# A gated attention-like and feed-forward block on one core: the skip term's sum over heads as two fp32r products instead of one fp32 product

## The chip, the cores and the metric

The kernel runs on one core of a Trainium2 chip. The metric is the device time of one execution in microseconds. A comparison of this kernel can tell about 2% from no change.

## What is computed

The reference takes `x` and `ctx` of shape (16, 128, 256). The 128 rows are 16 groups of 8 heads.

```python
def _L0_xattn_ref(v, k, bias, x1, x2, num_heads):
    ...
    kv = vr[:, :, :, None, :] * x2r[:, :, None, :, :]
    y = irfft(rfft(kv, n=fft_size) * k_f[None, :, None, None, :], n=fft_size)[..., :L]
    y = y + kv * skip                       # skip = bias per row of v
    out = jnp.einsum('bhijl,bhil->bhjl', y, x1r)
    return out.reshape(B, D, L)
...
x = x + tanh(g_xattn[0]) * _L0_xattn_ref(_layernorm(x), k, fside_S2_0, ctx_2048, ctx_2048, 8)
x = x + tanh(g_ffn[0]) * _L0_ffn_ref(_layernorm(x), ...)   # silu(x Wg) * (x Wu), then Wd, inner width 704
```

The part `kv * skip` of the einsum is, for each output head j, `x2[j] * sum over i of (bias[i] * v[i] * x1[i])`. So it needs one sum over the 8 heads of a batch, and then a product with `c`. That sum is the skip term's "sum over heads".

## The kernel before

The kernel cuts the 128 rows by group into 16 tiles of 128 partitions (16 batches by 8 heads) and 256 columns, and runs over steps k = 0 to 18. All engines follow one order that is written out by hand, with semaphores between them; every engine works its own list strictly in that order, so a wait holds up all that stands behind it. In step k the attention part of tile k is made in three waves: `scores(k, w)` on TensorE (L966) fills `g_ps`; VectorE masks three quarters of it with the Toeplitz kernel (`mask_most`, L781); ScalarE copies the last quarter (`take_quarter`, L548) and GpSimd masks it (`mask_quarter`, L388). `scores` of the next wave waits for both `mask_most` and `take_quarter` of the wave before. `mix(k - 1)` (L989, fp32) multiplies the masked tile by `cT_wide` into the left half of `out_ps`.

The skip term of tile h takes five operations: `times_bias` on ScalarE (L520, `vb`), `skip_terms` on GpSimd (L371, `vbc = vb * c`), `sum_skip` on TensorE (L1016, one fp32 product of the 0/1 matrix `same_b` with `vbc`, into the right half of `out_ps`), `skip_product` on VectorE (L796, times tanh and `c`), `add_skip` on GpSimd (L379, `xs = x + skip`). `residual1` (L807) adds `xs` to the mixed tile. `vbc` of tile k + 1 is made in step k, its sum in step k + 1. In an even step `sum_skip(k)` stands between the first and the second score wave, in an odd step between the second and the third.

The feed-forward part works on pairs of tiles, in fp32r high and low parts with three products each (L945 to L947): units 0 to 3 in an odd step, units 4 and 5 and the down product in the even one, its last piece in the next. Each unit's result goes ScalarE `silu` (L583), VectorE `times_up` (L822), and, from the second pair on, `h_high` (L604) and `h_low` (L394). The first pair's down product is in plain fp32 (L1057). Steps 0 to 3 are written out singly (EARLY = 3); from step 4 on a loop writes them, with one form for even steps and one for odd. GpSimd has no idle place between `mask_quarter(k, 1)` and `v_low(k + 2)` in an even step; what follows from `v_low` is `inverse_std2(k)` (L348), `normalize2(k)` (L564), `times_bias(k + 2)` and then `take_quarter(k + 1, 0)`.

In the trace one fp32 product is two MATMUL records; an fp32r product is one.

## Time and profile before

| what | value |
|---|---|
| median of 3 runs | 222.77 us (221.93 to 225.03) |
| the profiled execution's own time | 222.93 us |
| its span, first to last instruction | 221.0 us |
| TensorE busy | 201.1 us (91%) |
| TensorE weight loads | 161.9 us (73%) |
| VectorE busy | 166.9 us (76%) |
| GpSimd busy | 163.4 us (74%) |
| ScalarE busy | 134.3 us (61%) |
| mean granted TensorE clock | 0.961 |
| sum over heads (L1016) | 16 products, 32 records |

Busy time is the time in which an engine has an instruction of its own running; matmuls overlap, so the distance between starts tells what one costs in a stream. The span is 1.9 us shorter than the execution's time, and that rest lies before the first and after the last instruction.

### The profile page before, as it was taken

How to read it: one execution, taken by the hardware profiler on the slowest of the kernel's cores; microseconds unless marked ns; L12 is line 12 of the kernel's file. 1: busy time of each engine (PE TensorE's matmuls, PEld its weight loads, DVE VectorE, ACT ScalarE, POOL GpSimd, SP SyncE). 2: the span in 40 equal slices, each digit the busy share in tenths (PEclk: the TensorE clock that was granted, in tenths of full speed). 3: DMA queues.
4: the chain of work that ended last, by engine and by line, in shares of the span. 5: the costliest groups of instructions: out<-in, count | busy, mean ns of one | idle time of the engine just before them, and what ended most of it. 6: DMA issues, size and time to landing. Idle time of an engine off the chain costs nothing.

```text
span 221.0 us, 6425 instructions
## 1 busy us (share of the span) xinstructions
PE 201.1 (91%) x2438; PEld 161.9 (73%) x2438; DVE 166.9 (76%) x307; ACT 134.3 (61%) x292; POOL 163.4 (74%) x202
## 2 busy tenths in 40 slices
PE   7556776979999999999999999999999999998994
PEld 7433443676968788696969697878878796978983
DVE  6886898899978878878788777977987778734231
ACT  3567565658665875668664967387648644454350
POOL 7786797997967799769986897789796965633240
PEclk9955899799999999999999999999999999999999
DMA  5879839153526051705262243511240101000101
GB/s 135 290 224 351 263 116 342 38 191 98 165 92 199 28 184 57 260 5 169 71 201 86 81 159 112 180 64 59 84 134 8 66 3 49 3 0 3 47 0 47
DMA packets 22213, 25.77 MB, mean 117 GB/s; under 512 B 2664, under 2 KB 18088, under 8 KB 22056
## 3 DMA queue, kind: packets, MB, share of 16 engines
q1 hardware_dynamic: 21616, 24.85, 34.3%
q10 hardware_dynamic: 568, 0.53, 0.7%
q8 instruction: 19, 0.31, 0.6%
q14 instruction: 10, 0.08, 0.1%
HBM read 10.69 MB, written 2.10 MB: 58 GB/s over the span
## 4 chain that ended last, share of the span: by engine, by line
PE 81%; DVE 13%; issue 1%; ACT 1%; DMA 1%; SPq 1%; POOL 0%; DVEq 0%; POOLq 0%
PE out_ps L989 20%; PE unit_ps L945 15%; PE unit_ps L947 13%; PE unit_ps L946 13%; PE g_ps L966 11%; DVE A L781 7%; PE out_ps L1016 4%; PE turn_ps L1002 3%; PE unit_ps L1057 2%; DVE h L822 1%; DMA v_stk<-v_sp 1%; ACT gate L583 1%; DVE wgu_lo L841 1%; DVE of_head L848 1%; SPq L280 1%
## 5 line engine op out<-in xcount | busy, mean ns | idle before, releaser
L781 DVE TENSOR_TENSOR A<-g_ps,ins 128x1536 f32<-128x1536 f32 x48 | 84.3, 1757 | 16.9 <-PE g_ps L966 16.0
L388 POOL TENSOR_TENSOR A<-Gs,ins 128x512 f32<-128x512 f32 x48 | 62.9, 1310 | 17.0 <-ACT Gs L548 16.8
L945 PE MATMUL unit_ps<-xT_hi,wgu_hi 128*128 128x256 f32 x176 | 52.1, 296 | 2.1 <-DVE wgu_lo L841 1.1
L989 PE MATMUL out_ps<-A,cT_wide 128*32 128x128 f32 (+1 forms) x1024 | 50.4, 339 | 0.0
L946 PE MATMUL unit_ps<-xT_lo,wgu_hi 128*128 128x256 f32 x176 | 49.3, 280 | 0.0
L947 PE MATMUL unit_ps<-xT_hi,wgu_lo 128*128 128x256 f32 x176 | 49.3, 280 | 0.0
L394 POOL TENSOR_TENSOR h_lo<-h,h_hi 128x256 fp32r<-128x256 f32 x42 | 30.9, 739 | 23.0 <-ACT h_hi L604 23.0
L548 ACT ACTIVATE Gs<-g_ps 128x512 f32<-128x512 f32 x48 | 28.5, 593 | 21.1 <-PE g_ps L966 20.0
L989 PEld LDWEIGHTS out_ps<-A,cT_wide 128*32 128x32 f32 x1024 | 28.8, 112 | 15.2 <-issue 4.5
L966 PE MATMUL g_ps<-c_stk,v_stk 32*128 32x128 f32 (+1 forms) x512 | 28.8, 322 | 11.8 <-DVE A L781 9.1
L966 PEld LDWEIGHTS g_ps<-c_stk,v_stk 32*128 32x128 f32 x512 | 19.6, 197 | 24.5 <-DVE A L781 11.4
L822 DVE SCALAR_TENSOR_TENSOR h<-unit_ps,scal,gate 128x256 f32<-128x256 f32 (+1 forms) x48 | 23.2, 482 | 18.6 <-ACT gate L583 18.3
L945 PEld LDWEIGHTS unit_ps<-xT_hi,wgu_hi 128*128 128x128 f32 x176 | 33.1, 188 | 4.1 <-DVE wgu_lo L841 1.3
L583 ACT ACTIVATE gate<-unit_ps,scal 128x256 f32<-128x256 f32 (+1 forms) x48 | 22.6, 472 | 19.3 <-PE unit_ps L947 18.6
L946 PEld LDWEIGHTS unit_ps<-xT_lo,wgu_hi 128*128 128x128 f32 x176 | 33.2, 188 | 0.0
L947 PEld LDWEIGHTS unit_ps<-xT_hi,wgu_lo 128*128 128x128 f32 x176 | 33.1, 188 | 0.0
L945 PE MATMUL unit_ps<-wd_hi,h_hi 128*128 128x256 f32 x84 | 24.5, 292 | 1.1 <-DVE h L822 1.1
L947 PE MATMUL unit_ps<-wd_hi,h_lo 128*128 128x256 f32 x84 | 23.7, 282 | 0.0
L946 PE MATMUL unit_ps<-wd_lo,h_hi 128*128 128x256 f32 x84 | 23.7, 282 | 0.0
L604 ACT ACTIVATE h_hi<-h 128x256 fp32r<-128x256 f32 x42 | 17.4, 413 | 9.8 <-DVE h L822 9.7
L362 POOL TENSOR_TENSOR v_sp<-v,v_sp 128x256 fp32r<-128x256 f32 x16 | 12.2, 765 | 7.7 <-ACT v_sp L511 7.7
L945 PEld LDWEIGHTS unit_ps<-wd_hi,h_hi 128*128 128x128 f32 x84 | 15.9, 189 | 2.4 <-DVE h L822 1.7
(70 smaller groups left out, 295.0 us busy)
## 6 DMA issues: line engine op xcount, KB each, us to landing
ins<-packed SPq DMA_DIRECT2D x29, 256.0 KB, 3.6
c_stk<-c_sp SPq DMA_DIRECT2D x48, 128.0 KB, 2.3
v_stk<-v_sp SPq DMA_DIRECT2D x48, 128.0 KB, 2.1
out<-res SPq DMA_DIRECT2D x16, 128.0 KB, 2.8
wgu<-gate_up SPq DMA_DIRECT2D x1, 1408.0 KB, 7.1
wd<-down SPq DMA_DIRECT2D x1, 640.0 KB, 4.8
ins<-packed ACTq DMA_DIRECT2D x2, 256.0 KB, 5.4
ins<-packed SPq DMA_DIRECT2D x2, 128.0 KB, 2.6
```

The source lines that it names most:

```text
L388: nc.gpsimd.tensor_tensor(by_batch(A[:, a_slot(h, w), RG - 1, :], w), by_batch(Gs[:, w, :], w), T(h, w).unsqueeze(1).broadcast_to([P, n, B ...
L394: nc.gpsimd.tensor_tensor(h_lo[:, u, :], h_all[:, u, :], h_hi[:, u, :].bitcast(F32), ALU.subtract).then_inc(h_lo_ready, 1)
L548: nc.scalar.activation(Gs[:, w, :], g_ps[:, RG - 1, :], ACT.Copy).then_inc(quarter_out, 1)
L583: nc.scalar.activation(gate[lo:P, u % 2, :], unit_ps[0:rows, u % 2, 0:TOK], ACT.Silu, scale=scal[0:rows, GS + u:GS + u + 1]).then_inc(silu ...
L604: nc.scalar.activation(h_hi[:, u, :], h_all[:, u, :], ACT.Copy).then_inc(h_hi_ready, 1)
L781: nc.vector.tensor_tensor(by_batch(A[:, a_slot(h, w), 0:RG - 1, :].rearrange("p r n -> p (r n)"), w), by_batch(g_ps[:, 0:RG - 1, :].rearra ...
L822: nc.vector.scalar_tensor_tensor(out=h_all[lo:P, u, :], in0=unit_ps[lo:P, u % 2, at:at + TOK], scalar=scal[lo:P, US + u:US + u + 1], in1=g ...
L945: nc.tensor.matmul(dest, w_hi, a_hi, start=first, stop=False)
L946: nc.tensor.matmul(dest, w_hi, a_lo, start=False, stop=False)
L947: return nc.tensor.matmul(dest, w_lo, a_hi, start=False, stop=last)
L966: last = nc.tensor.matmul(g_ps[:, rg, n * width:(n + 1) * width], v_stk[rows, h % DEEP, bq, m], c_stk[rows, h % DEEP, bq, l], start=True, ...
L989: last = nc.tensor.matmul(out_ps[rg * QUAD:(rg + 1) * QUAD, mb * P:L], w_at, A[:, a_slot(h, w), rg, n * width:(n + 1) * width], start=((mb ...
```

## The change

From tile 4 on (`has_split_sum(h)`: EARLY < h < H, twelve tiles) the sum over heads is made of two fp32r products that accumulate: `same_b` with `vbc_hi` and `same_b` with `vbc_lo`. `vbc_hi` is a rounding copy of `vbc` on ScalarE (`skip_high`), `vbc_lo = vbc - vbc_hi` a subtraction on GpSimd (`skip_low`). Both have one buffer, and `skip_high(h)` waits until the sum of tile h - 1 is done. `skip_high(k + 1)` stands in an even step behind `spread_cT(k)` and in an odd step behind `take_quarter(k, 2)`; `skip_low(k + 1)` stands in an even step behind `c_low` and in an odd step behind `mask_quarter(k, 2)`; for tile 4 both are in step 3. Besides, `add_skip` writes `x + skip` into `skip` itself instead of `xs`, without its wait on `x1_ready`; the buffer's next writer, `skip_product`, waits on `x1_ready` instead of `xs_ready`. `same_b` is held in fp32r.

```diff
--- before.py
+++ after.py
@@ -93,6 +93,16 @@
     return k - 5 if k % 2 == 1 and 0 <= k - 5 < H else None
 
 
+def has_split_sum(h):
+
+    return EARLY < h < H
+
+
+def split_sums(h):
+
+    return h - EARLY
+
+
 def a_slot(h, w):
 
     return h % 2 if w == 0 else w + 1
@@ -115,7 +125,6 @@
             return ctx.enter_context(nc.semaphore(name))
 
         ins = sb("ins", [P, SLOTS, 4 * L])
-        xs = sb("xs", [P, 2, L])
         x1 = sb("x1", [P, XSLOTS, L])
         stats = sb("stats", [P, 2, 6])
         mv = sb("mv", [P, 2, 2])
@@ -133,6 +142,8 @@
         Gs = sb("Gs", [P, WAVES, BANK])
         vb = sb("vb", [P, 2, L])
         vbc = sb("vbc", [P, 2, L])
+        vbc_hi = sb("vbc_hi", [P, L], F32R)
+        vbc_lo = sb("vbc_lo", [P, L], F32R)
         skip = sb("skip", [P, 2, L])
         xn = sb("xn", [P, 2, L])
         xT_hi = sb("xT_hi", [P, 2, KC, TOK], F32R)
@@ -153,7 +164,7 @@
         wd = sb("wd", [P, NU, L])
         ident = sb("ident", [P, P])
         members = sb("members", [P, RG * BQ])
-        same_b = sb("same_b", [P, P])
+        same_b = sb("same_b", [P, P], F32R)
         bias_heads = sb("bias_heads", [NH, H, PACK - BIAS])
         of_head = sb("of_head", [NH, P])
         bias_all = sb("bias_all", [P, H])
@@ -187,6 +198,7 @@
         c_hi_ready, c_lo_ready, cT_ready = sem("c_hi_ready"), sem("c_lo_ready"), sem("cT_ready")
         vb_ready, vbc_ready, skip_done, skip_ready, xs_ready = (
             sem("vb_ready"), sem("vbc_ready"), sem("skip_done"), sem("skip_ready"), sem("xs_ready"))
+        vbc_hi_ready, vbc_lo_ready = sem("vbc_hi_ready"), sem("vbc_lo_ready")
         g_done, most_masked, quarter_out, quarter_masked = (
             sem("g_done"), sem("most_masked"), sem("quarter_out"), sem("quarter_masked"))
         mix_done, x1_ready = sem("mix_done"), sem("x1_ready")
@@ -370,13 +382,19 @@
                     pool.wait_ge(skip_done, h - 1)
                 nc.gpsimd.tensor_tensor(vbc[:, h % 2, :], vb[:, h % 2, :], c_row(h), ALU.mult).then_inc(vbc_ready, 1)
 
+            def skip_low(h):
+                if not has_split_sum(h):
+                    return
+                pool.wait_ge(vbc_hi_ready, split_sums(h))
+                nc.gpsimd.tensor_tensor(vbc_lo[:, :], vbc[:, h % 2, :], vbc_hi[:, :].bitcast(F32), ALU.subtract
+                                        ).then_inc(vbc_lo_ready, 1)
+
             def add_skip(h):
                 if not is_tile(h):
                     return
+
                 pool.wait_ge(skip_ready, h + 1)
-                if h >= 2:
-                    pool.wait_ge(x1_ready, h - 1)
-                nc.gpsimd.tensor_tensor(xs[:, h % 2, :], x_row(h), skip[:, h % 2, :], ALU.add).then_inc(xs_ready, 1)
+                nc.gpsimd.tensor_tensor(skip[:, h % 2, :], x_row(h), skip[:, h % 2, :], ALU.add).then_inc(xs_ready, 1)
 
             def mask_quarter(h, w):
                 if not is_tile(h):
@@ -443,6 +461,7 @@
             scale_down(1)
             mask_quarter(3, 2)
             add_skip(3)
+            skip_low(4)
             scale_down(2)
             c_low(5)
             scale_down(3)
@@ -467,9 +486,12 @@
                     h_low(b, 3)
                 if b is not None:
                     c_low(upcoming(k))
+                    skip_low(k + 1)
                 else:
                     skip_terms(k + 1)
                 mask_quarter(k, 2)
+                if b is None:
+                    skip_low(k + 1)
                 if has_split_down(b):
                     h_low(b, 4)
                 if a is not None:
@@ -518,6 +540,13 @@
                 if h >= 2:
                     act.wait_ge(vbc_ready, h - 1)
                 nc.scalar.activation(vb[:, h % 2, :], v[:, h % 2, :], ACT.Copy, scale=bias(h)).then_inc(vb_ready, 1)
+
+            def skip_high(h):
+                if not has_split_sum(h):
+                    return
+                act.wait_ge(vbc_ready, h + 1)
+                act.wait_ge(skip_done, h)
+                nc.scalar.activation(vbc_hi[:, :], vbc[:, h % 2, :], ACT.Copy).then_inc(vbc_hi_ready, 1)
 
             def c_high(h):
                 if not is_tile(h):
@@ -673,6 +702,7 @@
             c_high(5)
             gate_up_high(4)
             silu(0, 1)
+            skip_high(4)
             silu(0, 2)
             center1(5)
             normalize1(5)
@@ -692,6 +722,7 @@
                     take_quarter(k, 1)
                     times_bias(upcoming(k - 1))
                     spread_cT(k)
+                    skip_high(k + 1)
                     xT_high(k - 2)
                     c_high(upcoming(k))
                     silu(b, 4)
@@ -719,6 +750,7 @@
                         down_high(1)
                         down_high(2)
                     take_quarter(k, 2)
+                    skip_high(k + 1)
                     if a is not None:
                         silu(a, 0)
                         h_high(a, 0)
@@ -790,7 +822,7 @@
                 if h >= 1:
                     dve.wait_ge(mix_done, h)
                 if h >= 2:
-                    dve.wait_ge(xs_ready, h - 1)
+                    dve.wait_ge(x1_ready, h - 1)
                 if h == 0:
                     dve.wait_ge(tanh_ready, 1)
                 nc.vector.scalar_tensor_tensor(out=skip[:, h % 2, :], in0=out_ps[:, L:2 * L], scalar=tanh_g[:, 0:1],
@@ -805,7 +837,7 @@
                 if h >= XSLOTS:
                     dve.wait_ge(res_ready, h - XSLOTS + 1)
                 nc.vector.scalar_tensor_tensor(out=x1[:, h % XSLOTS, :], in0=out_ps[:, 0:L], scalar=tanh_g[:, 0:1],
-                                               in1=xs[:, h % 2, :], op0=ALU.mult, op1=ALU.add).then_inc(x1_ready, 1)
+                                               in1=skip[:, h % 2, :], op0=ALU.mult, op1=ALU.add).then_inc(x1_ready, 1)
 
             def xT_low(h):
                 if not is_tile(h):
@@ -1007,14 +1039,21 @@
                 if not is_tile(h):
                     return
                 pe.wait_ge(vbc_ready, h + 1)
+                if has_split_sum(h):
+                    pe.wait_ge(vbc_lo_ready, split_sums(h))
                 if h == 0:
                     pe.wait_ge(same_b_ready, 1)
                 else:
                     pe.wait_ge(skip_ready, h)
                 if h >= 2:
                     pe.wait_ge(x1_ready, h - 1)
-                nc.tensor.matmul(out_ps[:, L:2 * L], same_b[:, :], vbc[:, h % 2, :], start=True, stop=True
-                                 ).then_inc(skip_done, 1)
+                if has_split_sum(h):
+                    nc.tensor.matmul(out_ps[:, L:2 * L], same_b[:, :], vbc_hi[:, :], start=True, stop=False)
+                    last = nc.tensor.matmul(out_ps[:, L:2 * L], same_b[:, :], vbc_lo[:, :], start=False, stop=True)
+                else:
+                    last = nc.tensor.matmul(out_ps[:, L:2 * L], same_b[:, :].bitcast(F32),
+                                            vbc[:, h % 2, :], start=True, stop=True)
+                last.then_inc(skip_done, 1)
 
             def gate_up_chunk(dest, pair, at, w):
                 for c in range(KC):
```

TensorE around the sum of tile 4 (step 4), before, and then now. `g_ps` is the score wave, `out_ps<-A` the mix.

```order
L966 MATMUL g_ps<-c_stk,v_stk 128x256 x7
L1016 MATMUL out_ps<-vbc,same_b 128x256 [waits x1_ready,skip_ready,vbc_ready]
L989 MATMUL out_ps<-A,cT_wide 32x256 [waits skip_ready,quarter_masked,x1_ready,most_masked,cT_ready]
L989 MATMUL out_ps<-A,cT_wide 32x256 x11
L966 MATMUL g_ps<-c_stk,v_stk 128x256 [waits quarter_out,most_masked]
```

```order
L998 MATMUL g_ps<-c_stk,v_stk 128x256 x7
L1051 MATMUL out_ps<-vbc_hi,same_b 128x256 [waits skip_ready,x1_ready,vbc_lo_ready,vbc_ready]
L1052 MATMUL out_ps<-vbc_lo,same_b 128x256
L1021 MATMUL out_ps<-A,cT_wide 32x256 [waits skip_ready,quarter_masked,x1_ready,most_masked,cT_ready]
L1021 MATMUL out_ps<-A,cT_wide 32x256 x11
L998 MATMUL g_ps<-c_stk,v_stk 128x256 [waits quarter_out,most_masked]
```

One fp32 product became two fp32r products, with one more semaphore to wait on.

ScalarE in step 4, before and then now. `Gs` is `take_quarter(4, 1)`, `vb` is `times_bias(5)`, `cT_wide` is `spread_cT(4)`, `xT_hi` is `xT_high(2)`, `gate` is `silu(0, 4)`.

```order
L548 ACTIVATE Gs<-g_ps 128x512 [waits quarter_masked,g_done]
L520 ACTIVATE vb<-v,bias_all 128x256 [waits vbc_ready]
L539 ACTIVATE cT_wide<-ins 128x32x8 [waits mix_done,rest_loaded4]
L573 ACTIVATE xT_hi<-turn_ps 128x2x128 [waits xT_done]
L528 ACTIVATE c_sp<-ins 128x256 [waits c_stacked0,xc_loaded0]
L583 ACTIVATE gate<-unit_ps,scal 128x256 [waits h_ready,unit_done]
```

```order
L577 ACTIVATE Gs<-g_ps 128x512 [waits quarter_masked,g_done]
L542 ACTIVATE vb<-v,bias_all 128x256 [waits vbc_ready]
L568 ACTIVATE cT_wide<-ins 128x32x8 [waits mix_done,rest_loaded4]
L549 ACTIVATE vbc_hi<-vbc 128x256 [waits skip_done,vbc_ready]
L602 ACTIVATE xT_hi<-turn_ps 128x2x128 [waits xT_done]
L557 ACTIVATE c_sp<-ins 128x256 [waits c_stacked0,xc_loaded0]
L612 ACTIVATE gate<-unit_ps,scal 128x256 [waits h_ready,unit_done]
```

The copy `vbc_hi` of tile 5 stands ahead of `xT_hi`, `c_sp` and `gate`, and it waits on `vbc_ready`, which GpSimd gives.

GpSimd from the end of step 3 to the `vbc` of tile 5 in step 4, before and then now. `xs` is `add_skip(3)`, the `wd` are `scale_down(2)` to `scale_down(5)`, the first `rstd` is `inverse_std1(5)`, `A` is `mask_quarter(4, 0)`.

```order
L379 TENSOR_TENSOR xs<-ins,skip 128x256 [waits x1_ready,skip_ready]
L400 TENSOR_TENSOR wd<-wd,wd_s 128x256
L355 TENSOR_TENSOR c_sp<-ins,c_sp 128x256 [waits c_hi_ready]
L400 TENSOR_TENSOR wd<-wd,wd_s 128x256
L341 TENSOR_TENSOR rstd<-var_eps,minus_half 128x1 [waits moments1_ready]
L362 TENSOR_TENSOR v_sp<-v,v_sp 128x256 [waits v_hi_ready]
L348 TENSOR_TENSOR rstd<-var_eps,minus_half 128x1 [waits moments2_ready]
L400 TENSOR_TENSOR wd<-wd,wd_s 128x256
L388 TENSOR_TENSOR A<-Gs,ins 128x512 [waits rest_loaded4,quarter_out]
L400 TENSOR_TENSOR wd<-wd,wd_s 128x256
L371 TENSOR_TENSOR vbc<-vb,ins 128x256 [waits skip_done,vb_ready]
```

```order
L397 TENSOR_TENSOR skip<-ins,skip 128x256 [waits skip_ready]
L389 TENSOR_TENSOR vbc_lo<-vbc,vbc_hi 128x256 [waits vbc_hi_ready]
L418 TENSOR_TENSOR wd<-wd,wd_s 128x256
L367 TENSOR_TENSOR c_sp<-ins,c_sp 128x256 [waits c_hi_ready]
L418 TENSOR_TENSOR wd<-wd,wd_s 128x256
L353 TENSOR_TENSOR rstd<-var_eps,minus_half 128x1 [waits moments1_ready]
L374 TENSOR_TENSOR v_sp<-v,v_sp 128x256 [waits v_hi_ready]
L360 TENSOR_TENSOR rstd<-var_eps,minus_half 128x1 [waits moments2_ready]
L418 TENSOR_TENSOR wd<-wd,wd_s 128x256
L406 TENSOR_TENSOR A<-Gs,ins 128x512 [waits rest_loaded4,quarter_out]
L418 TENSOR_TENSOR wd<-wd,wd_s 128x256
L383 TENSOR_TENSOR vbc<-vb,ins 128x256 [waits skip_done,vb_ready]
```

One subtraction, `vbc_lo` of tile 4, came in at the second place; all else keeps its order.

GpSimd in an even step of the loop (step 8), from `h_low(b, 3)` to `inverse_std1(10)`, before and then now.

```order
L394 TENSOR_TENSOR h_lo<-h,h_hi 128x256 [waits h_hi_ready]
L355 TENSOR_TENSOR c_sp<-ins,c_sp 128x256 [waits c_hi_ready]
L388 TENSOR_TENSOR A<-Gs,ins 128x512 [waits quarter_out]
L394 TENSOR_TENSOR h_lo<-h,h_hi 128x256 [waits h_hi_ready]
L341 TENSOR_TENSOR rstd<-var_eps,minus_half 128x1 [waits moments1_ready]
```

```order
L412 TENSOR_TENSOR h_lo<-h,h_hi 128x256 [waits h_hi_ready]
L367 TENSOR_TENSOR c_sp<-ins,c_sp 128x256 [waits c_hi_ready]
L389 TENSOR_TENSOR vbc_lo<-vbc,vbc_hi 128x256 [waits vbc_hi_ready]
L406 TENSOR_TENSOR A<-Gs,ins 128x512 [waits quarter_out]
L412 TENSOR_TENSOR h_lo<-h,h_hi 128x256 [waits h_hi_ready]
L353 TENSOR_TENSOR rstd<-var_eps,minus_half 128x1 [waits moments1_ready]
```

Here `vbc_lo` of tile 9 came in between `c_sp` and `A`, which is `mask_quarter(8, 2)`.

## Rows read from the trace of the kernel before

**Rows 1.** The page's shares of the chain that ended last, by line.

```profile
PE out_ps L989 20%; PE unit_ps L945 15%; PE unit_ps L947 13%; PE unit_ps L946 13%; PE g_ps L966 11%; DVE A L781 7%; PE out_ps L1016 4%; PE turn_ps L1002 3%; PE unit_ps L1057 2%; DVE h L822 1%; DMA v_stk<-v_sp 1%; ACT gate L583 1%; DVE wgu_lo L841 1%; DVE of_head L848 1%; SPq L280 1%
```

**Rows 2.** Windows, steps 8 and 9: us, then PE, PEld, DVE, ACT, POOL busy, clock.

```profile
99.31:122.85 23.54, 23.54 (x306) 19.11 (x306) 19.17 (x36) 16.06 (x36) 19.62 (x24) 1.00 0.38 124
```

**Rows 3.** Timeline, step 8: start us, us, engine, line, op, count, [idle before].

```profile
99.24 0.51 PE L966 MATMUL g_ps<-c_stk,v_stk 32*128 32x256 f32 x8
...
99.67 0.70 PE L1016 MATMUL out_ps<-vbc,same_b 128*128 128x256 f32 x2
...
99.80 1.76 DVE L781 TENSOR_TENSOR A<-g_ps,ins 128x1536 f32<-128x1536 f32 x1 [0.62 <-PE g_ps L966]
...
100.30 1.50 PE L989 MATMUL out_ps<-A,cT_wide 128*32 128x256 f32 x24
...
101.73 0.39 PE L966 MATMUL g_ps<-c_stk,v_stk 32*128 32x256 f32 x4
```

**Rows 4.** Timeline, TensorE: six fp32r products, then the next fp32 one.

```profile
87.37 0.39 PE L945 MATMUL unit_ps<-wd_hi,h_hi 128*128 128x256 f32 x1
...
88.28 0.42 PE L989 MATMUL out_ps<-A,cT_wide 128*32 128x256 f32 x4
```

**Rows 5.** Timeline, step 2: two score waves, TensorE idle before both.

```profile
28.58 0.51 PE L966 MATMUL g_ps<-c_stk,v_stk 32*128 32x256 f32 x8 [2.07 <-DVE A L781]
...
30.95 0.39 PE L966 MATMUL g_ps<-c_stk,v_stk 32*128 32x256 f32 x4 [0.42 <-DVE A L781]
```

**Rows 6.** Timeline, step 9: second and third score wave.

```profile
113.65 0.51 PE L966 MATMUL g_ps<-c_stk,v_stk 32*128 32x256 f32 x8
...
114.21 1.76 DVE L781 TENSOR_TENSOR A<-g_ps,ins 128x1536 f32<-128x1536 f32 x1 [0.73 <-PE g_ps L966]
...
116.16 0.33 PE L966 MATMUL g_ps<-c_stk,v_stk 32*128 32x128 f32 x4
```

**Rows 7.** Timeline, GpSimd from step 3 to step 4.

```profile
49.56 0.73 POOL L400 TENSOR_TENSOR wd<-wd,wd_s 128x256 f32<-128x256 f32 x1
...
50.26 0.54 POOL L341 TENSOR_TENSOR rstd<-var_eps,minus_half 128x1 f32<-128x1 f32 x1
...
53.83 2.00 POOL L388 TENSOR_TENSOR A<-Gs,ins 128x512 f32<-128x512 f32 x1
...
56.49 0.73 POOL L371 TENSOR_TENSOR vbc<-vb,ins 128x256 f32<-128x256 f32 x1
```

**Rows 8.** Timeline, ScalarE, VectorE and TensorE around step 4.

```profile
50.89 0.51 ACT L502 ACTIVATE v<-v,rstd 128x256 f32<-128x256 f32 x1 [0.47 <-POOL rstd L341]
...
52.12 0.59 ACT L548 ACTIVATE Gs<-g_ps 128x512 f32<-128x512 f32 x1
...
55.52 0.39 ACT L573 ACTIVATE xT_hi<-turn_ps 128x256 fp32r<-128x256 f32 x1 [0.21 <-PE turn_ps L1002]
...
56.93 0.47 ACT L583 ACTIVATE gate<-unit_ps,scal 128x256 f32<-128x256 f32 x1 [0.72 <-PE unit_ps L947]
...
58.24 0.38 PE L1057 MATMUL unit_ps<-wd,h 128*128 128x256 f32 x1
```

**Rows 9.** Timeline, GpSimd in step 8.

```profile
103.37 0.73 POOL L371 TENSOR_TENSOR vbc<-vb,ins 128x256 f32<-128x256 f32 x1 [0.18 <-ACT vb L520]
...
106.79 1.28 POOL L388 TENSOR_TENSOR A<-Gs,ins 128x512 f32<-128x512 f32 x1
...
108.72 0.56 POOL L341 TENSOR_TENSOR rstd<-var_eps,minus_half 128x1 f32<-128x1 f32 x1
```

**Rows 10.** Timeline, ScalarE from step 8 to step 9.

```profile
109.37 0.51 ACT L502 ACTIVATE v<-v,rstd 128x256 f32<-128x256 f32 x1 [0.89 <-POOL rstd L341]
...
111.74 0.51 ACT L564 ACTIVATE xn<-xn,rstd 128x256 f32<-128x256 f32 x1 [0.50 <-POOL rstd L348]
...
112.56 0.58 ACT L548 ACTIVATE Gs<-g_ps 128x512 f32<-128x512 f32 x1
```

**Rows 11.** The same view of a stretch of step 3, clock 0.79.

```profile
39.00:44.00 5.00, 4.94 (x63) 3.77 (x64) 4.14 (x11) 3.20 (x8) 4.74 (x6) 0.79 0.10 35
```

## The prediction, made before the changed kernel ran

> **What bounds the kernel now.** I read the chain of waits first. TensorE has most of it, and the product to be changed, L1016, has 4% [rows 1]; 4% of 221 us is 9 us for fourteen sums that stand in the chain, about 0.63 us each. Then the windows by stretch: in steps 8 and 9, which repeat as steps 10 to 13, TensorE is busy for 23.54 of 23.54 us, VectorE 19.17, ScalarE 16.06, GpSimd 19.62 [rows 2]. So each microsecond taken off TensorE's list is won, as long as nobody else comes last. Whether somebody does is read from the timeline, wait by wait, and that is where this change is decided: TensorE is only just the last.
>
> **What a sum costs TensorE.** The fp32 sum starts at 99.67 and the mix behind it at 100.30 [rows 3]: 0.63 us. Six fp32r products of the same shape (128x128 by 256), also between a score wave and fp32 work, take from 87.37 to 88.28, 0.91 us [rows 4]. Neighbours within them start 0.12 us apart (six times 0.12 is 0.71, and 0.20 is the changeover). Two of them and the changeover are 0.44 us. The gain for TensorE alone is 0.19 us a sum, and 12 x 0.19 = 2.3 us.
>
> The Trainium skill, "FP8 and Floating Point Precision", section Matmul Precision, says that a true fp32 product is four passes through the array; with the spacing of N/2.4 + 2.5 ns from its page "TensorE: Matmul & The Clock Gate" (Part 2) four passes become two of 109 ns, and the gain would be 0.22 us a sum, 2.6 us in all. The rows give 0.19; the trace nearly agrees.
>
> **How much of it VectorE lets through.** A score wave waits for the mask of the wave before. In step 2 TensorE stood idle before both waves of [rows 5], so their distance, 30.95 - 28.58 = 2.37 us, is the shortest that VectorE allows. In step 8 the distance with the sum between them is 101.73 - 99.24 = 2.49 [rows 3]. TensorE could make it 2.30, VectorE stops it at 2.37: the gain is 0.12, not 0.19. In step 9 the sum lies between waves two and three, 116.16 - 113.65 = 2.51 [rows 6], and 2.38 remains (0.56 from the wave to the mask, 1.76 mask, 0.06 to the wave): 0.13. All twelve sums stand in such a gap. So at most 6 x 0.12 + 6 x 0.13 = 1.5 us can be won.
>
> **Step 4 loses it again.** Two additions meet there.
> - GpSimd works through the end of step 3 without a pause: `scale_down` 49.56, `inverse_std1(5)` 50.26, 0.70 apart [rows 7]. `vbc_lo(4)` stands ahead of them and costs one such place, +0.70. ScalarE waited 0.47 us for that `rstd` [rows 8], so `normalize1(5)` goes from 50.89 to 51.59 and `take_quarter(4, 0)` from 52.12 to 52.82. GpSimd stays 0.70 late up to `vbc(5)`: 57.19 instead of 56.49 [rows 7], end 57.92.
> - ScalarE now has `vbc_hi(5)` ahead of `xT_hi`, `c_sp` and `silu(0, 4)`, and it waits for `vbc(5)`. So ScalarE, which did `xT_hi` at 55.52 [rows 8], stands until 57.98. Then come the copy, `xT_hi`, `c_sp` and `silu`: about 0.30 + 0.28 + 0.41 us between their starts, so `silu(0, 4)` starts at 58.97 instead of 56.93 [rows 8].
>
> From the start of `silu` it is 1.04 us to the point where TensorE may start the down product (`gate` 0.47, `times_up` 0.48 by its group's mean, 0.04 to 0.05 for each handover). That makes 60.0 instead of 58.24 [rows 8]: **+1.75 us**. Step 4's own gain of 0.12 lies ahead of this wait and is lost in it, as is the delay of `take_quarter(4, 0)`. Bounds: if GpSimd were not late, `vbc(5)` would end at 57.22, and the wait would be 1.05. Below that it needs `vbc(5)` earlier than before, which one thing can give: `mask_quarter(4, 0)` took 2.00 us there [rows 7] against a mean of 1.31 of its kind, because VectorE split weights at the same time. If the shift takes it out of that overlap, up to 0.7 us comes back, again 1.05. On the other side another stretched subtraction of up to 0.5 gives 2.25. I take 1.75, the value by unchanged durations.
>
> **The even steps 6, 8, 10, 12.** ScalarE's copy costs nothing here: in step 8 `vbc(9)` runs 103.37 to 104.10 [rows 9], when ScalarE is about done with `spread_cT`; `xT_hi` comes 0.4 us later and its users have over 0.4 us. GpSimd's subtraction isn't free. It comes between `c_sp` and `mask_quarter(8, 2)`, at 106.79 [rows 9], with 0.1 us of slack there: that mask and all behind it move by 0.60 us. `inverse_std1(10)` moves from 108.72 to 109.32; ScalarE waits for it (`v`, idle 0.89, [rows 10]), GpSimd's `v_low` waits for ScalarE, ScalarE's `xn` for GpSimd (idle 0.50, [rows 10]), and `take_quarter(9, 0)` stands two places behind, at 112.56. It moves to 113.16 and ends at 113.74; the second score wave of step 9, which waits for it, can start at 113.80. It started at 113.65 [rows 6] and would come at 113.53 with step 8's gain. So this pair of steps loses 0.15 instead of winning 0.12, then wins 0.13 in the odd half: about 0. I take 0 for each of the four pairs; by hops read to some 0.05 us it lies between +0.15 and -0.25 (the subtraction hidden). I also rest on the `h_lo` pieces of the down product: GpSimd delivers them 0.6 us later, and they seem to keep about 0.2 us.
>
> **The rest.** Step 5 wins 0.13. In step 14 no tile is prepared for later, so GpSimd has room: steps 14 and 15 win 0.12 + 0.13. In the odd steps `skip_high` and `skip_low` stand ahead of ScalarE's and GpSimd's waits for the next unit of the feed-forward part, which hide them; without that cover they would cost what the even steps' ones do, up to 0.3 us a step. `add_skip` in place costs and saves nothing: the same shape on the same engine, and the dropped waits were long met. The cast of `same_b` happens once.
>
> **The sum.** +1.75 (step 4) - 0.13 (step 5) + 4 x 0 (steps 6 to 13) - 0.25 (steps 14, 15) = +1.4 us on the profiled execution's own 222.93 us (span 221.0 and 1.9 around it): 224.3. That execution lies 0.16 above the median shown, so against 222.77 it is 224.1. I forecast **224.2 us**, within 2%.
>
> **Rivals.**
> - **The subtraction is hidden in the even steps**, step 4 stalls as said: 222.93 + 1.75 - (1.5 - 0.12) = 223.3. For it: my hops are small differences; in steps 6 and 7 the chain seems looser. Against it: GpSimd has no gap there. Chance 0.2.
> - **No stall in step 4, VectorE lets through what is said above**: 222.93 - 1.5 = 221.4; with the four pairs still at 0 it is 222.4. It needs `vbc(5)` ready by 56, and against that stand two rows of GpSimd. Chance 0.14.
> - **Everything TensorE saves is won**: 222.93 - 2.3 = 220.6 by the rows. Against: the 2.37 us of [rows 5]. By the rule of four passes from the Trainium skill it would be 220.3. Chance 0.03.
> - **Slower: the clock falls behind the stall in step 4.** TensorE's clock was granted at 0.79 in 39.0 to 44.0 [rows 11], a mix of the levels 2.4 and 1.2 GHz, after idle times of some 2 us like the one of [rows 5]. A stall of 1.5 us at 58.5 could do the same, and 5 us at 0.79 cost 1.1 us; 7 us cost 1.5. That gives 225.4 to 225.8. It decides from a stall near 2 us on. Against: a stall at the lower bound is only half as long as the idle times ahead of that fall. Chance 0.1.
> - **It does not do what it says**: each fp32r product costs a changeover of its own and nothing is saved; then the gains above vanish and 224.7 remains. Against: [rows 4]. Chance 0.03.
>
> **How the numbers follow.** My own case has the remaining 0.5, with 223.3 to 225.0 by the bounds of the stall (1.05 to 2.25) and of the pairs. The range 221.8 to 225.6 takes in the first rival and most of the clock case. What a measurement can tell from no change is about 2%, 218.3 to 227.2. Faster than that nothing here can reach but by chance, 0.01; slower needs the clock case and the pairs on the bad side together, 0.03; within 2%, 0.96.
>
> **What would show it.** In the profile after: `vbc_hi` records of 0.4 us on ScalarE, and in step 4 one with an idle time of 1 to 2 us before it, released by GpSimd's `vbc`; TensorE idle before the first L1057-type product, put down to VectorE's `h`; the steps 8 to 13 at 23.5 us a pair, with a short idle of TensorE before the second wave of the odd step, and waves next to a sum 2.37 to 2.38 us apart; sums that take 0.44 us. The prediction is wrong if step 4 has no such idle, if the pairs take 23.3 us, or if `h_lo` comes after TensorE in the down product, which would make the pairs longer than before.

## The result

| | before | changed |
|---|---|---|
| median of 15 runs each | 222.43 us (221.71 to 225.03) | 223.8 us (222.86 to 226.26) |
| ratio, 95% interval | | 1.0065 [1.0037, 1.0093] |
| profiled execution's span | 221.0 us | 221.8 us |

The change makes the kernel 1.4 us slower, well within 2% and clear of zero. The page of the kernel before has this chain, and the page of the changed kernel these engine totals and this chain:

```profile
PE 81%; DVE 13%; issue 1%; ACT 1%; DMA 1%; SPq 1%; POOL 0%; DVEq 0%; POOLq 0%
```

```profile
PE 199.1 (90%) x2438; PEld 161.6 (73%) x2438; DVE 166.0 (75%) x307; ACT 137.4 (62%) x304; POOL 171.5 (77%) x214
...
PE 58%; POOL 16%; DVE 13%; ACT 4%; issue 4%; DMA 2%; SPq 1%; ACTq 0%; POOLq 0%; DVEq 0%
```

TensorE has 2.0 us less work, GpSimd has 8.1 us more and ScalarE 3.1. TensorE's share of the chain fell from 81% to 58%, and GpSimd, which had 0% of it, has 16%: another engine now comes last at several places.

**The starts of the score waves say where.** The starts are TensorE's first `g_ps` product of each wave, read from the timelines (L966 before, L998 after; the line shifts by a few in the experiments). Distances in us, from `scores(k, 0)` to `scores(k', 0)`; the last column runs from `scores(15, 0)` to the end of the span:

| kernel | step 4 | step 5 | 6 + 7 | 8 + 9 | 10 + 11 | 12 + 13 | step 14 | rest |
|---|---|---|---|---|---|---|---|---|
| before | 11.98 | 12.43 | 24.16 | 23.54 | 23.56 | 23.54 | 11.26 | 39.86 |
| changed | 13.35 | 12.31 | 24.10 | 23.66 | 23.68 | 23.67 | 11.14 | 39.74 |
| two products only | 11.85 | 12.30 | 24.00 | 23.30 | 23.31 | 23.29 | 11.14 | 39.74 |
| one product only | 11.85 | 12.32 | 24.01 | 23.30 | 23.30 | 23.30 | 11.14 | 39.77 |
| parts only | 13.36 | 12.47 | 24.23 | 23.80 | 23.80 | 23.80 | 11.26 | 39.81 |
| in place only | 11.98 | 12.45 | 24.14 | 23.56 | 23.55 | 23.54 | 11.26 | 39.84 |
| low part late | 13.38 | 12.31 | 24.00 | 23.30 | 23.28 | 23.31 | 11.14 | 39.72 |
| high part late in step 4 | 13.01 | 12.30 | 24.08 | 23.65 | 23.67 | 23.64 | 11.13 | 39.77 |
| the same, again | 12.35 | 12.30 | 24.09 | 23.66 | 23.67 | 23.67 | 11.13 | 39.79 |
| split from tile 6 | 11.98 | 12.45 | 24.10 | 23.69 | 23.67 | 23.67 | 11.14 | 39.70 |
| split from tile 5 | 13.01 | 12.31 | 24.09 | 23.66 | 23.64 | 23.64 | 11.13 | 39.74 |
| both late | 12.34 | 12.30 | 24.01 | 23.30 | 23.30 | 23.30 | 11.14 | 39.76 |
| both late, from tile 5 | 11.98 | 12.30 | 24.00 | 23.29 | 23.30 | 23.30 | 11.14 | 39.71 |

Changed minus before: +1.37 - 0.12 - 0.06 + 0.12 + 0.12 + 0.13 - 0.12 - 0.12 = +1.32 us, close to the 1.4 us of the medians. What lies ahead of `scores(4, 0)` differs from run to run (last section), so the spans of two profiles alone would mislead: they differ by only 0.8. Two of the profiled executions (one product only, 225.49 us, and in place only, 226.9 us) belong to a slower state, over 1.5% above the fastest of their kernel, and only their distances from `scores(4, 0)` on are used, which agree with those of fast executions.

**The sum itself.** TensorE in step 8 of the changed kernel, in the columns of [rows 3]:

```profile
99.91 0.51 PE L998 MATMUL g_ps<-c_stk,v_stk 32*128 32x256 f32 x8
...
100.34 0.38 PE L1051 MATMUL out_ps<-vbc_hi,same_b 128*128 128x256 f32 x1
...
100.56 0.28 PE L1052 MATMUL out_ps<-vbc_lo,same_b 128*128 128x256 f32 x1
...
100.77 1.50 PE L1021 MATMUL out_ps<-A,cT_wide 128*32 128x256 f32 x24
...
102.28 0.39 PE L998 MATMUL g_ps<-c_stk,v_stk 32*128 32x256 f32 x4
```

The two fp32r products take 0.43 us to the next start (100.34 to 100.77) where the fp32 one took 0.63 [rows 3]. The two waves are 2.37 us apart, down from 2.49, and not 2.30.

The Trainium skill, "FP8 and Floating Point Precision", section Matmul Precision, counts four passes for true fp32; an estimate from it, with the spacing from the Trainium skill, "TensorE: Matmul & The Clock Gate" (Part 2), is 0.22 us saved a sum. The trace nearly agrees: 0.20.

**Step 4.** All engines, the changed kernel, the rows that answer to [rows 7] and [rows 8]:

```profile
50.15 0.51 PE L998 MATMUL g_ps<-c_stk,v_stk 32*128 32x256 f32 x8
...
50.42 0.54 POOL L353 TENSOR_TENSOR rstd<-var_eps,minus_half 128x1 f32<-128x1 f32 x1
...
51.05 0.51 ACT L524 ACTIVATE v<-v,rstd 128x256 f32<-128x256 f32 x1 [1.16 <-POOL rstd L353]
...
52.27 0.59 ACT L577 ACTIVATE Gs<-g_ps 128x512 f32<-128x512 f32 x1
...
53.01 0.51 PE L998 MATMUL g_ps<-c_stk,v_stk 32*128 32x256 f32 x8 [0.49 <-ACT Gs L577]
...
54.33 1.30 POOL L406 TENSOR_TENSOR A<-Gs,ins 128x512 f32<-128x512 f32 x1
...
56.27 0.75 POOL L383 TENSOR_TENSOR vbc<-vb,ins 128x256 f32<-128x256 f32 x1
...
57.05 0.42 ACT L549 ACTIVATE vbc_hi<-vbc 128x256 fp32r<-128x256 f32 x1 [1.65 <-POOL vbc L383]
...
57.95 0.46 ACT L612 ACTIVATE gate<-unit_ps,scal 128x256 f32<-128x256 f32 x1
...
58.45 0.48 DVE L854 SCALAR_TENSOR_TENSOR h<-unit_ps,scal,gate 128x256 f32<-128x256 f32 x1 [0.25 <-ACT gate L612]
...
58.98 0.48 PE L1096 MATMUL unit_ps<-wd,h 128*128 128x256 f32 x1 [0.75 <-DVE h L854]
```

Before, `scores(4, 0)` stood here:

```profile
50.67 0.51 PE L966 MATMUL g_ps<-c_stk,v_stk 32*128 32x256 f32 x8
```

Counted from `scores(4, 0)`, `rstd` comes 0.68 us later than before. ScalarE's `v` and `Gs` follow it, and TensorE waits 0.49 us for `Gs` before the second wave. Then ScalarE stands 1.65 us for GpSimd's `vbc` ahead of the high part, and all behind it is late: `silu` at 57.95, `times_up` at 58.45, and TensorE starts the down product at 58.98 after 0.75 us of idle time. That is 8.83 us after `scores(4, 0)`; before, it was 7.57. The clock is full through it (columns as in [rows 2]; [rows 11] had 0.79 in step 3 before):

```profile
50.00:64.00 14.00, 12.76 (x149) 9.72 (x148) 11.53 (x22) 8.92 (x20) 11.75 (x15) 1.00 0.36 111
```

**The even steps from 8 on.** The changed kernel, the rows that answer to [rows 9], [rows 10] and [rows 6]:

```profile
108.06 1.29 POOL L406 TENSOR_TENSOR A<-Gs,ins 128x512 f32<-128x512 f32 x1
...
110.01 0.55 POOL L353 TENSOR_TENSOR rstd<-var_eps,minus_half 128x1 f32<-128x1 f32 x1
...
110.65 0.51 ACT L524 ACTIVATE v<-v,rstd 128x256 f32<-128x256 f32 x1 [1.62 <-POOL rstd L353]
...
113.03 0.51 ACT L593 ACTIVATE xn<-xn,rstd 128x256 f32<-128x256 f32 x1 [1.02 <-POOL rstd L360]
...
113.85 0.57 ACT L577 ACTIVATE Gs<-g_ps 128x512 f32<-128x512 f32 x1
...
114.56 0.51 PE L998 MATMUL g_ps<-c_stk,v_stk 32*128 32x256 f32 x8 [0.30 <-ACT Gs L577]
...
116.93 0.33 PE L998 MATMUL g_ps<-c_stk,v_stk 32*128 32x128 f32 x4
```

Counted from `scores(8, 0)` (99.91 here, 99.24 before), `mask_quarter(8, 2)` starts 0.60 us later than before, `rstd` 0.62, ScalarE's `v` 0.61, `xn` 0.62, `Gs` 0.62. TensorE waits 0.30 us for `Gs` before the second wave of step 9, which comes 14.65 us after `scores(8, 0)` instead of 14.41. The third wave follows in 2.37 us instead of 2.51. Over 74 to 200 us the waits of TensorE are these (engine, what waited, for whom: us in all, times, longest), in the changed kernel and then before. The wait for `Gs`, once in each of steps 9, 11 and 13, is new:

```profile
PE g_ps L998 <- ACT Gs L577: 0.9, 3, 0.3
PE unit_ps L977 <- DVE h L854: 0.8, 2, 0.5
```

```profile
PE unit_ps L945 <- DVE h L822: 0.7, 2, 0.4
```

### The profile page after: what moved, and what is told of

It reads as the page before. It is cut to its first block, busy times and chain, and to the rows that moved or that the text cites. A ratio compares the mean times of both kernels' runs of the same rounds, so it can differ in the third digit from the quotient of the medians.

```text
span 221.8 us, 6459 instructions
## 1 busy us (share of the span) xinstructions
PE 199.1 (90%) x2438; PEld 161.6 (73%) x2438; DVE 166.0 (75%) x307; ACT 137.4 (62%) x304; POOL 171.5 (77%) x214
## 4 chain that ended last, share of the span: by engine, by line
PE 58%; POOL 16%; DVE 13%; ACT 4%; issue 4%; DMA 2%; SPq 1%; ACTq 0%; POOLq 0%; DVEq 0%
PE out_ps L1021 13%; PE unit_ps L977 11%; PE unit_ps L979 10%; PE unit_ps L978 9%; PE g_ps L998 9%; DVE A L813 8%; POOL A L406 5%; POOL h_lo L412 3%; PE unit_ps L1096 3%; DMA ins<-packed 2%; ACT Gs L577 2%; DVE h L854 2%; POOL wd L418 2%; PE turn_ps L1034 1%; POOL v_sp L374 1%
## 5 line engine op out<-in xcount | busy, mean ns | idle before, releaser
L406 POOL TENSOR_TENSOR A<-Gs,ins 128x512 f32<-128x512 f32 x48 | 62.0, 1293 | 13.6 <-ACT Gs L577 13.6
L998 PE MATMUL g_ps<-c_stk,v_stk 32*128 32x128 f32 (+1 forms) x512 | 28.4, 318 | 13.8 <-DVE A L813 9.5
L998 PEld LDWEIGHTS g_ps<-c_stk,v_stk 32*128 32x128 f32 x512 | 19.5, 195 | 26.0 <-issue 11.9
```

The costliest lines, as they stand in the source:

```text
L406: nc.gpsimd.tensor_tensor(by_batch(A[:, a_slot(h, w), RG - 1, :], w), by_batch(Gs[:, w, :], w), T(h, w).unsqueeze(1).broadcast_to([P, n, B ...
L998: last = nc.tensor.matmul(g_ps[:, rg, n * width:(n + 1) * width], v_stk[rows, h % DEEP, bq, m], c_stk[rows, h % DEEP, bq, l], start=True, ...
```

## The experiments

The runs take the change apart: TensorE's saving and its cap (1, 2), the added work without the saving (3), `x` in place (4), and the places of the two added instructions (5 to 10). The rivals were that TensorE's saving counts in full, that the added instructions cost by being there, and that only one of the two mechanisms, ScalarE's wait in step 4 and GpSimd's subtraction in the even steps, exists. "Measured" gives the time as a ratio to the kernel before, run beside it, with its 95% interval. All these ratios lie within 2% of no change. "Pairs" are two steps, an even one and the odd one behind it, from step 8 to 13. Distances come from one profile of each kernel.

**1. TensorE's part alone.**

```diff
-                nc.tensor.matmul(out_ps[:, L:2 * L], same_b[:, :], vbc[:, h % 2, :], start=True, stop=True
...
+                if EARLY < h:
+                    nc.tensor.matmul(out_ps[:, L:2 * L], same_b[:, :], vbc_r[:, h % 2, :], start=True, stop=False)
+                    last = nc.tensor.matmul(out_ps[:, L:2 * L], same_b[:, :], vbc_r[:, h % 2, :], start=False, stop=True)
```

(`vbc_r` is written by `skip_terms` in fp32r from tile 4 on. The kernel leaves out the low part and counts the rounded `vbc` twice; `x` is added in place, as in the change.)

> The kernel before, with the sum of tiles 4 to 15 as two fp32r products of the same rounded vbc, which GpSimd's existing product writes; no high and low part is made (the low part is left out of the result), and x is added in place. So TensorE has the changed kernel's work and the other engines have their old work. My theory (VectorE's mask holds the next score wave 2.37 us behind the last): each gap with a sum shrinks by 0.12 to 0.13 us, not by 0.19; a pair of steps from step 8 on takes 23.29 us instead of 23.54, and the kernel 1.5 us less than before (ratio 0.993). Rival (all that TensorE saves is won): gaps shrink by 0.19, a pair takes 23.16, the kernel 2.3 us less (0.990).

Measured 0.9934 [0.9897, 0.9971], pairs of 23.30 us. The waves around the sum in step 8:

```profile
98.42 0.51 PE L965 MATMUL g_ps<-c_stk,v_stk 32*128 32x256 f32 x8
...
99.29 1.50 PE L988 MATMUL out_ps<-A,cT_wide 128*32 128x256 f32 x24
...
100.80 0.51 PE L965 MATMUL g_ps<-c_stk,v_stk 32*128 32x256 f32 x8
```

99.29 to 100.80 is 1.51, and the mix takes 1.43 when it isn't held up (100.30 to 101.73 in [rows 3]); in the 0.08 between TensorE stands behind the mask, and the distance is 2.38. The rival's 23.16 is excluded.

**2. One product instead of two.**

```diff
-                    nc.tensor.matmul(..., vbc_r[:, h % 2, :], start=True, stop=False)
-                    last = nc.tensor.matmul(..., vbc_r[:, h % 2, :], start=False, stop=True)
+                    last = nc.tensor.matmul(..., vbc_r[:, h % 2, :], start=True, stop=True)
```

(Against run 1. The low part is left out here too.)

> As the run with two fp32r products and no parts, but with a single fp32r product for the sum. My theory: TensorE's 0.12 us per tile more are not seen, since VectorE's mask already sets the distance of the two waves: a pair stays at 23.29 us and the kernel at 1.5 us less than before. Rival: another 0.12 us a tile is won, a pair takes 23.05 or less, the kernel 2.9 to 3.7 us less than before.

Measured 0.9926 [0.9884, 0.9968] and again pairs of 23.30, although the sum now takes 0.31 us (0.63, 0.43 and 0.31 for the three forms). The waves are still 2.37 us apart:

```profile
102.89 0.51 PE L965 MATMUL g_ps<-c_stk,v_stk 32*128 32x256 f32 x8
...
103.33 0.38 PE L1016 MATMUL out_ps<-vbc_r,same_b 128*128 128x256 f32 x1
...
103.44 1.76 DVE L780 TENSOR_TENSOR A<-g_ps,ins 128x1536 f32<-128x1536 f32 x1 [0.60 <-PE g_ps L965]
...
103.64 1.50 PE L988 MATMUL out_ps<-A,cT_wide 128*32 128x256 f32 x24
...
105.26 0.39 PE L965 MATMUL g_ps<-c_stk,v_stk 32*128 32x256 f32 x4
```

Over a quarter less of the sum's time brings nothing. The mask ends at 105.20, and the wave follows at 105.26. So VectorE's mask sets the distance.

**3. The parts without the gain.**

```diff
-                if has_split_sum(h):
-                    nc.tensor.matmul(..., vbc_hi[:, :], start=True, stop=False)
-                    last = nc.tensor.matmul(..., vbc_lo[:, :], start=False, stop=True)
-                else:
+                if True:
                     last = nc.tensor.matmul(out_ps[:, L:2 * L], same_b[:, :].bitcast(F32), vbc[:, h % 2, :], ...)
```

> The changed kernel with the parts made and waited for as there, but the sum itself in fp32 as before (the parts are not used). It has the costs without the gain. My theory: pairs of steps 8 to 13 take 23.80 us (the second wave of the odd step comes when GpSimd's chain lets it, whatever TensorE saves, so only the odd step's 0.13 is lost against the changed kernel), step 4 stays at 13.3; time 222.4 + 1.3 + 0.8 + up to 0.5 = 224.5 to 225, ratio to before 1.010. Rival (gains and costs add up singly): the pairs take 23.67 + 0.38 = 24.05 and the ratio is 1.013.

Measured 1.0112 [1.0063, 1.016] and pairs of 23.80, step 4 at 13.36. The pairs and step 4 speak against adding up (the ratio alone can't tell 1.010 from 1.013): in step 4 and in the even steps TensorE's saving is worth nothing, since what it waits for comes when GpSimd and ScalarE let it. Only the odd steps' 0.13 is lost against the changed kernel.

**4. x added in place, alone.** The edit is that of the change in `add_skip`, `skip_product` and `residual1`.

> The kernel before, with x added to the skip term in place and nothing else. My theory: no difference, ratio 1.000 and pairs of 23.54 us. Rival (the dropped buffer and the other wait matter): anything beyond 0.3%.

Measured 1.0006 [0.9959, 1.0053], which is wider than the 0.3% of the rival, but every distance is within 0.02 us of before. Neutral from step 4 on.

**5. GpSimd's low part late.**

```diff
                     c_low(upcoming(k))
-                    skip_low(k + 1)
...
                 add_skip(k)
+                if b is not None:
+                    skip_low(k + 1)
```

> The changed kernel with only GpSimd's low part moved to the end of the even steps, behind add_skip. My theory: the pairs of steps 8 to 13 take 23.29 us instead of 23.67 (GpSimd's lateness behind mask_quarter(k, 2) was all that held the second wave of the odd step), step 4 keeps its 13.3 us; time 222.4 + 1.3 - 1.4 = about 222.3, ratio to before 1.000. Rival (ScalarE's high part ahead of xT_high holds the pairs): they stay at 23.6 or more.

Measured 1.001 [0.9961, 1.006], pairs of 23.30, step 4 at 13.38. The same instruction on the same engine is 0.37 us a pair cheaper in another place: GpSimd does it (`vbc_lo`) where it would wait for the next quarter, and 0.17 us of that wait are still left:

```profile
112.25 0.74 POOL L389 TENSOR_TENSOR vbc_lo<-vbc,vbc_hi 128x256 fp32r<-128x256 f32 x1
...
113.16 1.28 POOL L406 TENSOR_TENSOR A<-Gs,ins 128x512 f32<-128x512 f32 x1 [0.17 <-ACT Gs L578]
```

TensorE's wait for `Gs` is gone from 74 to 200 us, and this is all that is left:

```profile
PE unit_ps L978 <- DVE h L855: 0.8, 2, 0.5
```

**6. ScalarE's high part later, in step 4 alone.**

```diff
                     spread_cT(k)
-                    skip_high(k + 1)
+                    if k > 4:
+                        skip_high(k + 1)
...
                     silu(b, 4)
+                    if k == 4:
+                        skip_high(k + 1)
```

> The changed kernel, with only the high part of tile 5 moved: in step 4 it stands behind silu(0,4) instead of ahead of xT_high(2). My theory: step 4 goes from 13.35 to about 12.2 us (GpSimd's 0.7 us lateness still delays take_quarter(4,0) by some 0.15 to 0.3), steps 8 to 13 stay at 23.67 a pair; time about 1.1 us below the changed kernel's, ratio to before 1.001. Rival (the wait only moves to GpSimd's lateness): step 4 stays above 13 us.

Measured 1.0004 [0.9969, 1.0039]. The pairs kept 23.64 to 23.67, but step 4 took 13.01, not 12.2: a miss. TensorE's wait ahead of the down product was gone, and it waited 1.2 us for `take_quarter(4, 0)` instead. So I ran it again.

> The run with the high part of tile 5 behind silu(0,4) once more, to see whether its step 4 of 13.01 us repeats. My theory: there GpSimd came 0.66 us later out of step 3 than in the changed kernel's profile, by the overlaps of the start, and take_quarter(4,0) came late by as much; with GpSimd as in that profile step 4 takes 12.3 us, with GpSimd late again 13.0, and the delay is in TensorE's wait for Gs in either case. Rival: a wait of TensorE that isn't for Gs appears.

Measured 221.86 us in its one run, step 4 at 12.35 us. TensorE's waits in steps 4 and 5, first run and second:

```profile
PE g_ps L1001 <- ACT Gs L577: 1.2, 1, 1.2
```

```profile
PE g_ps L1001 <- ACT Gs L577: 0.5, 1, 0.5
```

Both delays are in the wait for `Gs`. In the first run GpSimd's `inverse_std1(5)` started 0.93 us after `scores(4, 0)`, in the second 0.29. In step 3 of the first run GpSimd's `vbc` and `vbc_lo` took 1.18 us each, in the second 0.74 and 0.73. So part of step 4's cost depends on how GpSimd leaves the start of the kernel. Over all profiles the first run is the exception: where `vbc_lo(4)` is made in step 3, `inverse_std1(5)` starts 0.26 to 0.29 us after `scores(4, 0)` in five others; where it isn't, 0.41 to 0.44 us before it in seven.

**7. The split from tile 6 on.**

```diff
-    return EARLY < h < H
+    return EARLY + 2 < h < H
...
-    return h - EARLY
+    return h - EARLY - 2
```

> The changed kernel with the split sum from tile 6 on, tiles 4 and 5 in fp32. My theory: steps 3 to 5 are as before (step 4 at 11.98 us), the pairs of steps 8 to 13 stay at 23.67, three pairs at +0.13, steps 6 and 7 at -0.06, steps 14 and 15 win 0.26: time within 0.2 us of before, ratio 1.000. Rival (step 4 was not the place): the ratio stays at 1.005 or more.

Measured 0.9964 [0.9918, 1.0009]. Steps 4 and 5 are within 0.02 us of before, the rest within 0.04 of the changed kernel. From step 4 to the end this kernel is 0.07 us behind before, the changed one 1.32: the loss against before lies in step 4.

**8. The split from tile 5 on.** As above with EARLY + 1.

> The changed kernel with the split sum from tile 5 on: GpSimd has no vbc_lo(4) in step 3, so it is not 0.7 us late in step 4, but ScalarE still waits in step 4 for vbc(5) ahead of silu(0,4). My theory: that wait alone costs about 0.95 us of the changed kernel's 1.37, scores(4,0) to scores(5,0) takes 12.9 us (before 11.98, changed 13.35), and TensorE does not wait for take_quarter(4,0). Pairs of steps 8 to 13 at 23.67, ratio to before 1.002 to 1.004. Rival (GpSimd's lateness out of step 3 was the cause): step 4 takes 12.0 to 12.3.

Measured 1.0031 [1.0, 1.0062] with step 4 at 13.01. Without GpSimd's extra instruction in step 3, ScalarE's wait costs 1.03 us alone. TensorE doesn't wait for `Gs`, and the cost stands as its wait for the down product's input:

```profile
PE unit_ps L1096 <- DVE h L854: 0.8, 1, 0.8
```

**9. Both parts late.** The low part as in 5, and the high part moved in all even steps:

```diff
                     spread_cT(k)
-                    skip_high(k + 1)
...
                     if has_split_down(b):
                         h_high(b, 5)
+                    skip_high(k + 1)
```

> The changed kernel with both parts made later in the even steps: ScalarE's high part behind the last h_high of the step (where ScalarE waits for an rstd), GpSimd's low part at the end of the step, behind add_skip (where GpSimd waits for the next quarter). Odd steps and step 3 as in the changed kernel. My theory: the wait of step 4 goes (scores(4,0) to scores(5,0) 11.9 to 12.2 us instead of 13.35, before 11.98) and the pairs take 23.29 us instead of 23.67: 222.4 - 1.3 = 221.1 us, ratio to before 0.994. Rival (the added instructions cost by being there, through the port that VectorE and GpSimd share or the engines' load): the pairs stay above 23.5 and the ratio at 1.00 or more.

Measured 0.9947 [0.991, 0.9984]: the change now makes the kernel faster. The distances from step 4 to the end are 0.9 us below before, which is 0.4%; I had expected 1.3. In step 9 `Gs` is ready at 112.80 and TensorE isn't held up by it, as it gets to the wave only at 113.28:

```profile
112.23 0.57 ACT L578 ACTIVATE Gs<-g_ps 128x512 f32<-128x512 f32 x1
...
113.28 0.39 PE L999 MATMUL g_ps<-c_stk,v_stk 32*128 32x256 f32 x4
```

Step 4 took 12.34, above the 11.9 to 12.2 that I expected, and 0.36 more than before: GpSimd comes 0.7 us late out of step 3, and TensorE waits 0.5 us for `take_quarter(4, 0)`.

**10. Both late, from tile 5 on.**

> Both parts late in the even steps and the split sum from tile 5 on. My theory: step 4 is back at 11.98 us, step 5 takes 12.3, the pairs 23.30; the time from scores(4,0) to the end is 1.3 us below before and 0.36 below the run with both parts late from tile 4 on. Ratio to before 0.993 to 0.995. Rival (something else in step 4 holds TensorE): step 4 stays at 12.3.

Measured 0.9923 [0.9887, 0.9959], median 221.28 us, step 4 at 11.98. This beats both kernels, and its distances from step 4 to the end are 1.3 us below before and 0.4 below run 9; the ratios of runs 9 and 10 alone can't be told apart. With `vbc_lo(4)` gone from step 3, step 4's last 0.36 us are gone too.

## Why the prediction came out as it did

- **TensorE saves 0.19 us a sum.** 0.63 us became 0.43, so 0.20.
- **VectorE lets 0.12 to 0.13 through.** Waves 2.37 us apart in even and odd steps; runs 1 and 2 show the cap, the second with a product taken away for nothing.
- **Step 4: the mechanism was right, the size was off.** The term was +1.75 us, measured +1.37. What failed is the length of GpSimd's path to `vbc(5)`. I moved its end by the whole 0.70 us that GpSimd was late; from `scores(4, 0)` to the end of `vbc(5)` it was 6.55 us before, I expected 7.25, and it was 6.87. `mask_quarter(4, 0)` had taken 2.00 us [rows 7] and now took 1.30, because it came out of VectorE's way, while the operation ahead of it was stretched from 0.73 to 1.08:

```profile
52.81 0.97 DVE L873 TENSOR_TENSOR wgu_lo<-wgu,wgu_hi 128x768 fp32r<-128x768 f32 x1
...
53.29 1.08 POOL L418 TENSOR_TENSOR wd<-wd,wd_s 128x256 f32<-128x256 f32 x1
```

  This is the case that I had named as able to give up to 0.7 back and then not taken; about half of it came, and that is the 0.38 us between 7.25 and 6.87. Two smaller misses cancel: ScalarE's copy and what follows it up to the down product took 1.96 us behind `vbc(5)`, 0.12 less than I added up, and from the down product's start to `scores(5, 0)` it was 4.52 us against 4.41 before, for which no run shows a reason.

  The Trainium skill, "SBUF — State Buffer", section Who interferes with whom, says that a VectorE instruction with two SBUF inputs contends with a GpSimd instruction that reads SBUF. The trace agrees: the `wd` product, which starts 0.48 us into VectorE's `wgu_lo`, takes 1.08 us, and in [rows 7], with no `wgu_lo` beside it, it took 0.73.
- **Its two causes.** Run 8 gives ScalarE's wait alone as 1.03 us (the prediction's lower bound was 1.05), run 9 GpSimd's lateness alone as 0.36; together 1.39 against 1.37. That both exist is shown. That they add up so closely is in part luck: in run 9 the lateness reaches TensorE by `Gs`, in the changed kernel by `vbc(5)`, which is 0.32 us later.
- **Even steps: 0 expected, +0.12 to +0.13 a pair measured for steps 8 to 13.** The shift of GpSimd's chain was as predicted (0.60 to 0.62 us at each hop). What failed is the last hop: I let TensorE start 0.06 us after `Gs` ends, as it does behind VectorE's mask. It starts 0.14 after it (113.85 + 0.57 to 114.56), and 0.15 after it in step 4 (52.27 + 0.59 to 53.01). That is 0.08 of the 0.12 us. For steps 6 and 7 it was -0.06; I had treated them like the others.
- **Step 5, steps 14 and 15.** -0.13 and -0.25 expected, -0.12 and -0.24 measured.
- **In place: neutral**, as said. `h_lo` was in time, as its absence among TensorE's waits from 74 to 200 us shows.
- **The rivals.** The subtraction is not hidden; the stall of step 4 exists; TensorE's full saving isn't won. The clock stayed at 1.00 through step 4; TensorE's idle time came in two pieces of 0.49 and 0.75 us, so the longer stall that the clock rival needs was not put to the test.
- **The sum.** +1.4 forecast, +1.32 by the distances. Two errors of opposite sign, -0.38 in step 4 and +0.37 in steps 8 to 13, cancel, so that the total is nearer than its terms is luck. The bounds that I gave for my case, 223.3 to 225.0, are also narrower than the ends of its two terms together, about 222.6 to 225.4.

## What to carry to other kernels

A saving on the busiest engine is worth no more than what the next wait behind it leaves; read the shortest distance that this wait allows where the engine already stood idle (here 2.37 us between two waves) before adding up savings. On engines that work a list in order, the place of an added instruction can matter more than its length: the same copies and subtractions made the kernel 0.65% slower in one place and 0.5% faster in another, where their engines wait anyway. And an instruction that waits for another engine, put ahead of work that feeds the critical one, passes on what of the wait the work behind it can't take up: in step 4 of run 8 ScalarE waited 1.93 us for `vbc(5)`, and the kernel lost 1.03.

## What the runs showed that I had not expected

The time ahead of step 4 differs between profiles by more than this change moves. `scores(4, 0)` came at 49.4 to 50.8 us in ten of the profiles, at 52.3 in one (parts only) and at 54.71 and 54.78 in two (one product only, in place only), and these last two have the later distances of the others of their kind to 0.03 us. The window 33 to 44 us of the profile before and of parts only (columns as in [rows 2], the clock third from the end):

```profile
33.00:44.00 11.00, 8.97 (x115) 5.83 (x116) 9.52 (x19) 6.54 (x15) 9.20 (x11) 0.84 0.58 196
```

```profile
33.00:44.00 11.00, 8.83 (x105) 5.36 (x104) 8.46 (x16) 6.46 (x15) 9.22 (x11) 0.72 0.58 194
```

TensorE's granted clock is 0.84 in the one and 0.72 in the other, each a mix of its levels 2.4 and 1.2 GHz, and of these two the later start goes with the lower clock. Whether the one causes the other, and what decides which start a run gets, no run here shows. For comparing kernels the distances from step 4 on were far sharper than the medians, whose intervals are 0.6 us and more to each side.
